# Interference stage: low halves moved from GpSimd to VectorE, with a new order of weights and splits

**Profiler page.** One profiled execution on the slowest core, in us unless ns is written; L12 is line 12 of the kernel. 1 busy time (PEld: TensorE's weight loads), 2 busy tenths in 40 slices (PEclk: granted clock), 3 DMA queues, 4 the chain that ended last, 5 costly groups with the idle time before them and its releaser, 6 DMA issues. The chain is left out here.

```text
span 3081.7 us, 38497 instructions
## 1 busy us (share of the span) xinstructions
PE 2857.4 (93%) x14416; PEld 2339.1 (76%) x14416; DVE 1317.8 (43%) x1653; ACT 1020.6 (33%) x1463; POOL 247.3 (8%) x273
## 2 busy tenths in 40 slices
PE   8999999998999999999889999999798987887677
PEld 7888888886888888888668888888677766665565
DVE  4222221226611163111155555555431498888643
ACT  3222221123511143111153333334333444434343
POOL 3300000001100010000100000000000211111000
PEclk9999999998999999999999999999899998898888
DMA  5222221222421242222131111111675211111130
GB/s 175 76 75 75 75 75 51 71 75 96 147 76 49 77 170 89 75 75 76 61 106 56 55 54 54 54 54 41 177 224 173 86 41 41 51 44 61 38 120 14
DMA packets 161834, 253.11 MB, mean 82 GB/s; under 512 B 14946, under 2 KB 80498, under 8 KB 161524
## 3 DMA queue, kind: packets, MB, share of 16 engines
q1 hardware_dynamic: 142932, 191.50, 20.3%
q0 software_dynamic: 18848, 60.91, 5.4%
HBM read 177.91 MB, written 74.45 MB: 82 GB/s over the span
## 5 line engine op out<-in xcount | busy, mean ns | idle before, releaser
L386 PE MATMUL enc_acc<-enc_src_hi,enc_w_hi 128*128 128x512 f32 x2176 | 851.1, 391 | 20.2 <-DVE enc_w_lo L280 12.5
L387 PE MATMUL enc_acc<-enc_src_lo,enc_w_hi 128*128 128x512 f32 x2176 | 848.7, 390 | 0.0
L390 PE MATMUL enc_acc<-enc_src_hi,enc_w_lo 128*128 128x512 f32 x2176 | 671.3, 390 | 0.0
L280 DVE TENSOR_TENSOR enc_w_lo<-enc_w_stage,enc_w_hi 128x512 fp32r<-128x512 f32 x272 | 187.9, 692 | 1032.5 <-ACT enc_w_hi L195 1032.5
L195 ACT ACTIVATE enc_w_hi<-enc_w_stage 128x512 fp32r<-128x512 f32 x272 | 172.3, 634 | 1067.5 <-PE enc_acc L390 1066.9
L386 PEld LDWEIGHTS enc_acc<-enc_src_hi,enc_w_hi 128*128 128x128 f32 x2176 | 409.8, 188 | 113.0 <-issue 10.2
L390 PEld LDWEIGHTS enc_acc<-enc_src_hi,enc_w_lo 128*128 128x128 f32 x2176 | 409.5, 188 | 85.4
L387 PEld LDWEIGHTS enc_acc<-enc_src_lo,enc_w_hi 128*128 128x128 f32 x2176 | 409.9, 188 | 84.4
L1519 PE MATMUL int_ps<-int_w_hi,int_a_hi 128*128 128x512 f32 x512 | 213.2, 416 | 75.3 <-POOL int_a_lo L1189 75.3
L769 PE MATMUL att_ps<-att_s_hi,att_w_hi 128*128 128x512 f32 x512 | 204.0, 398 | 25.0 <-DVE att_w_lo L645 24.3
L1520 PE MATMUL int_ps<-int_w_lo,int_a_hi 128*128 128x512 f32 x512 | 210.2, 411 | 0.0
(11 more groups left out here) (195 smaller groups left out, 3649.3 us busy)
## 6 DMA issues: line engine op xcount, KB each, us to landing
enc_w_stage<-w_enc SPq DMA_DIRECT2D x272, 256.0 KB, 2.6
pre<-enc_out_stage POOLq DMA_DIRECT2D x136, 256.0 KB, 2.4
enc_src_stage<-pre POOLq DMA_DIRECT2D x32, 512.0 KB, 3.7
att_stage<-pre SPq DMA_DIRECT2D x64, 256.0 KB, 4.5
mixed<-att_out_st SPq DMA_DIRECT2D x32, 512.0 KB, 3.1
out_stage<-mixed SPq DMA_DIRECT2D x128, 128.0 KB, 3.4
attn<-out_out_st SPq DMA_DIRECT2D x16, 1024.0 KB, 4.7
int_stage<-attn SPq DMA_DIRECT2D x32, 512.0 KB, 3.5
```

What stands on the lines that cost most here:

```text
L280: dve.tensor_tensor(w_lo[:, k % RING, :], w_stage[:, k % RING, :], w_hi[:, k % RING, :].bitcast(F32), ALU.subtract).then_inc(w_ready, 1)
L386: pe.matmul(acc[:, 2 * mt + h, :], hi, src_hi[:, k, cols], start=k == 0, stop=False)
L387: pe.matmul(acc[:, 2 * mt + h, :], hi, src_lo[:, k, cols], start=False, stop=False)
L390: last = pe.matmul(acc[:, 2 * mt + h, :], lo, src_hi[:, k, cols], start=False, stop=k == KT - 1)
```

**Starting point.**

| what | value |
|---|---|
| median of three runs | 3083.43 us |
| the profiled execution's own time, and its span | 3083.35 us, 3081.7 us |
| busy in the whole span: TensorE, VectorE, ScalarE, GpSimd | 2857.4, 1317.8, 1020.6, 247.3 us |
| TensorE's matmuls in the interference begin, end (tiles) | 2394.2 us, about 2836 us |
| two GpSimd low halves one chunk apart begin at | 2680.01 and 2739.53 us |

**Computes.**

```python
R = einsum('bnd,ned->bne', attn_r, int_Wr) - einsum('bnd,ned->bne', attn_i, int_Wi)
I = einsum('bnd,ned->bne', attn_r, int_Wi) + einsum('bnd,ned->bne', attn_i, int_Wr)
Ri, Ii = (R[:, :, None, :], I[:, :, None, :])
Rj, Ij = (R[:, None, :, :], I[:, None, :, :])
phase = arctan2(Ii * Rj - Ri * Ij, Ri * Rj + Ii * Ij)
f = cos(phase) * strength[..., None]
sup_r = einsum('bijd,bjd->bd', f, R)
sup_i = einsum('bijd,bjd->bd', f, I)
norm = sqrt(sum(sup_r ** 2 + sup_i ** 2, axis=-1, keepdims=True) + 1e-08)
sup_r, sup_i = sup_r / norm, sup_i / norm
mr = sup_r @ meas_Mr.T - sup_i @ meas_Mi.T
mi = sup_r @ meas_Mi.T + sup_i @ meas_Mr.T
```

**Change tried.** GpSimd makes no low halves any more; VectorE makes those of the token tiles and of the measurement's weights, at fixed places in its queue. A weighing waits for the count of begun weights at which its own target's weight is there (`BEGUN`), where it waited for all the weights begun up to its pair. VectorE forms pair 2 before it weighs pair 1. On ScalarE the weights of pairs 0, 1 and 3 begin earlier relative to the splits and inverses, and the splits of the next tiles come later.

```diff
@@ -1091,6 +1091,7 @@
             return new, 2 * p - new
 
         TERMS = before(N_PAIRS)[1]
+        BEGUN = (2, 2, 3, 4)
 
 
         def ahead(c, i):
@@ -1184,24 +1185,6 @@
                                     quarter[:, :].unsqueeze(1).broadcast_to([P, CHUNKS, NT * NT]),
                                     ALU.mult).then_inc(quarter_set, 1)
 
-            def split_attn(c, n):
-                pool.wait_ge(hi_done, staged(c, n))
-                nc.gpsimd.tensor_tensor(a_lo[:, n % 2, 0:2, :], stage[:, n % 2, :, :],
-                                        a_hi[:, n % 2, 0:2, :].bitcast(F32), ALU.subtract).then_inc(a_split, 1)
-
-            def split_meas(t):
-                pool.wait_ge(meas_hi, t + 1)
-                nc.gpsimd.tensor_tensor(m_of("lo", t), stage[:, t % 2, :, :], m_of("hi", t).bitcast(F32),
-                                        ALU.subtract).then_inc(meas_split, 1)
-
-            for n in range(NT):
-                split_attn(0, n)
-            with pool.Fori(1, CHUNKS) as c:
-                for n in range(NT):
-                    split_attn(c, n)
-            for t in range(2 * M_TILES):
-                split_meas(t)
-
         @block.scalar
         def _(act):
             act.sem_inc(free, NT)
@@ -1282,43 +1265,42 @@
                 if not first(c):
                     norm_squares(c - 1)
                 inverse(c, 2)
-                if exists(c, 0):
-                    split_hi(*ahead(c, 0))
                 act.wait_ge(strength_set, c + 1)
                 begin_weights(c, 0)
                 if not first(c):
                     norm_inverse(c - 1)
+                if exists(c, 0):
+                    split_hi(*ahead(c, 0))
                 take(c, 3)
                 if exists(c, 0):
                     split_neg(*ahead(c, 0))
+                if last:
+                    x_part(IM)
+                begin_weights(c, 1)
                 inverse(c, 3)
                 if not first(c):
                     scale_sup(c - 1)
                 if last:
-                    x_part(IM)
                     split_meas(2)
+                    negate()
                     split_meas(3)
                 if exists(c, 1):
                     split_hi(*ahead(c, 1))
-                begin_weights(c, 1)
-                if exists(c, 1):
                     split_neg(*ahead(c, 1))
-                if last:
-                    negate()
+                begin_weights(c, 3)
                 if exists(c, 2):
                     split_hi(*ahead(c, 2))
-                begin_weights(c, 3)
+                if not last:
+                    take(c + 1, 0)
                 if exists(c, 2):
                     split_neg(*ahead(c, 2))
                 if not last:
-                    take(c + 1, 0)
+                    take(c + 1, 1)
                     inverse(c + 1, 0)
-                    take(c + 1, 1)
-                    if exists(c, 3):
-                        split_hi(*ahead(c, 3))
                     inverse(c + 1, 1)
-                    if exists(c, 3):
-                        split_neg(*ahead(c, 3))
+                if exists(c, 3):
+                    split_hi(*ahead(c, 3))
+                    split_neg(*ahead(c, 3))
 
             split_hi(0, 0)
             split_neg(0, 0)
@@ -1374,6 +1356,16 @@
                 dve.tensor_tensor(unit[:, :, n, :], z[:, :, n, :],
                                   w[:, n, :].unsqueeze(1).broadcast_to([P, 2, D]), ALU.mult).then_inc(units, 1)
 
+            def split_lo(c, n):
+                dve.wait_ge(hi_done, staged(c, n))
+                dve.tensor_tensor(a_lo[:, n % 2, 0:2, :], stage[:, n % 2, :, :],
+                                  a_hi[:, n % 2, 0:2, :].bitcast(F32), ALU.subtract).then_inc(a_split, 1)
+
+            def split_meas(t):
+                dve.wait_ge(meas_hi, t + 1)
+                dve.tensor_tensor(m_of("lo", t), stage[:, t % 2, :, :], m_of("hi", t).bitcast(F32),
+                                  ALU.subtract).then_inc(meas_split, 1)
+
             def pair(c, p):
                 i, j = PAIRS[p]
                 done = N_PAIRS * c + p + 1
@@ -1394,11 +1386,11 @@
             def weigh(c, p):
 
                 dve.wait_ge(cosine, N_PAIRS * c + p + 1)
-                new, old = before(p + 1)[0], before(p)[1]
+                old = before(p)[1]
                 for a, b, is_first in terms(p):
                     if is_first:
                         continue
-                    dve.wait_ge(begun, NT * c + new)
+                    dve.wait_ge(begun, NT * c + BEGUN[b])
                     if old:
                         dve.wait_ge(weighted, TERMS * c + old)
                     dve.scalar_tensor_tensor(out=w[:, b, :], in0=f[:, p % 2, :], scalar=s_now[:, a, b:b + 1],
@@ -1446,21 +1438,31 @@
                 if not first(c):
                     norm_scale(c - 1)
                 unit_vector(c, 2)
+                if exists(c, 0):
+                    split_lo(*ahead(c, 0))
                 pair(c, 1)
                 if not first(c):
                     norm_refine(c - 1)
                 add_squares(c, 3)
+                if last:
+                    x_rest(IM)
+                pair(c, 2)
                 dve.wait_ge(strength_set, c + 1)
                 weigh(c, 1)
-                pair(c, 2)
                 weigh(c, 2)
+                if last:
+                    split_meas(2)
                 unit_vector(c, 3)
+                if exists(c, 1):
+                    split_lo(*ahead(c, 1))
                 if last:
-                    x_rest(IM)
+                    split_meas(3)
                 pair(c, 3)
                 pair(c, 4)
                 weigh(c, 3)
                 apply(c, 0, before(4)[1])
+                if exists(c, 2):
+                    split_lo(*ahead(c, 2))
                 weigh(c, 4)
                 apply(c, 1, before(5)[1])
                 if not last:
@@ -1468,23 +1470,31 @@
                 pair(c, 5)
                 weigh(c, 5)
                 if not last:
+                    add_squares(c + 1, 1)
                     unit_vector(c + 1, 0)
                 apply(c, 2, TERMS)
-                if not last:
-                    add_squares(c + 1, 1)
+                if exists(c, 3):
+                    split_lo(*ahead(c, 3))
                 apply(c, 3, TERMS)
 
+            for n in range(2):
+                split_lo(0, n)
             for t in range(W_LOADS):
                 dve.wait_ge(hi_done, t + 3)
                 dve.tensor_tensor(w3_lo[:, t, :, :], stage[:, t % 2, :, :], w3_hi[:, t, :, :].bitcast(F32),
                                   ALU.subtract).then_inc(w_split, 1)
             dve.wait_ge(quarter_set, 3)
-            add_squares(0, 0)
+            for n in range(2):
+                split_lo(0, n + 2)
+                add_squares(0, n)
             unit_vector(0, 0)
-            add_squares(0, 1)
+            split_lo(1, 0)
             chunk(0)
-            with dve.Fori(1, CHUNKS - 1) as c:
+            with dve.Fori(1, CHUNKS - 2) as c:
                 chunk(c)
+            chunk(CHUNKS - 2)
+            split_meas(0)
+            split_meas(1)
             x_rest(RE)
             chunk(CHUNKS - 1)
             norm_scale(CHUNKS - 1)
```

**Outcome.** The edit saved 1.6% of the run time.

The changed kernel takes 3032.85 us (median; 3031.8 to 3032.93) where the kernel before took 3083.14 us beside it: 50.3 us less, a ratio of 0.9836 with a 95% interval of 0.9819 to 0.9853. The forecast was 3041 us, a gain of 42.

The account below looks back on a forecast made before the run. VectorE's queue was taken as the bound: 7.0 - 4.9 + 4.7 = 6.8 us a chunk, about 41 us over six periods, plus perhaps 2 in the measurement, about 42 in total; predicted 3041 us, range 3032 to 3055.

Parts of the forecast that it names:

- What bounds the stage: Interference stage: VectorE's queue sets the pace, busy 52.30 us of a 59.50 us chunk, against 48.08 for TensorE's matmuls.
- That the low halves reach TensorE in time: Token tiles: low halves made by VectorE should arrive in time, each asked for while the tile before still runs.
- GpSimd's subtractions stretch VectorE's instructions, 7.0 us a chunk: VectorE's queue: four instructions stretched beside GpSimd subtractions return to normal length, saving 1.93 + 0.97 + 1.99 + 2.13 = 7.0 us a chunk.
- Four subtractions of VectorE's own, 4.9 us: VectorE's queue: four subtractions of 128x1024 taken over, about 1.23 us each, give back 4.9 us a chunk.
- The wait of 4.69 us for the weight of pair 1: VectorE's weighing of pair 1 waits for a weight it doesn't write; needing target 0 alone, it should lose this wait.
- Six equal periods: Chunk loop: six chunk periods, each 6.8 us shorter at about 52.8 us, give about 41 us.
- The seventh period yields nothing: Last chunks: almost no gain, as the first half's vectors load after the last tile's matmuls, a wait of 8.2 us.
- About 2 us in the measurement: Chunk 7: the imaginary remainder moves ahead, saving perhaps 2 us for the measurement's matmuls.
- The way to slower, VectorE stopping at each low half for ScalarE: VectorE's in-order queue: four waits for ScalarE's high halves, about 3 us each, 12 us a chunk, about 3119 us; slower 0.03.

**Why the prediction was right in direction and too small in size.**

The main cause of the 50.3 us is a shorter queue on VectorE, which paces a chunk: from 59.60 to 51.97 us on average. The runs split it into two causes that help each other. The wait of VectorE for a weight is gone by new orders and waits, which alone gave 27.4 us. And GpSimd no longer makes the low halves (what is left of a float32 behind its high half) and so no longer stretches VectorE's instructions: this gave 7.4 us alone and 23.0 on top of the other.

- **What bounds the stage.** The prediction took VectorE's queue as the bound. That held: after the change VectorE is busy 49.6 of 51.96 us of a chunk, and the measured terms of its queue, 7.0 - 4.3 + 4.7 = 7.4 us, make nearly all of the 7.63 gained (the other 0.2 is not taken apart). TensorE's granted clock rose too, from 0.89 to 0.99 of full speed in a chunk, but it is idle between tiles both before and after, so its speed doesn't set the period. That the low halves reach TensorE in time held in part: its first matmuls of the tiles waited 44.3 us for them in all, for 75.3 before.
- **GpSimd's subtractions stretch VectorE's instructions, 7.0 us a chunk.** The mechanism was right. With the low halves put back on GpSimd and all else of the change kept, the kernel took 3056.3 us, 23.5 us more than the changed kernel, and four VectorE instructions a chunk were 2.03 to 2.14 us longer. That is 8.3 us a chunk; in the old order one of the four subtractions fell partly into VectorE's wait and cost about 0.9 us only. So 7.0 was the right reading of the old order and too little for the new one. The Trainium skill, in "SBUF — State Buffer", section "SBUF: two separate sides", says that a GpSimd instruction that reads SBUF and a VectorE instruction with two SBUF inputs take a shared port pair by an exclusive lock, and that "the other fully blocks"; the trace agrees, as a product of 1.22 us that began 0.31 us after a GpSimd subtraction ended 1.09 us after it was done.
- **Four subtractions of VectorE's own, 4.9 us.** They add 1.02 to 1.13 us each, 4.3 a chunk: the instructions around a low half start that much further apart than in the kernel with the low halves on GpSimd. The term was taken from durations of 1.23 us, but most neighbours overlap by about 0.1 us, and two of the low halves stand ahead of an instruction that did not overlap with the one before it. With the low halves alone moved a chunk came to 56.84 us, 2.8 us less.
- **The wait of 4.69 us for the weight of pair 1.** The wait went, as forecast. But the reason given first, the new condition of the wait, isn't what removes it in this kernel: with the old condition put back the kernel took 3033.3 us, and nothing changed. The new order does it: ScalarE begins the weight ahead of an inverse, which the prediction asked for pair 2's sake, and pair 2 is formed first. The condition is another way to the same end: alone, in the kernel before, it gave 27.1 us, and the weighing of pair 2 then still waited 1.30 us. ScalarE's order is worth 10 us or more: with its old order the gain was 40.3 us.
- **Six equal periods.** This is the step that was mis-sized most. The prediction counted 6.8 us six times, 41 us, up to the beginning of chunk 6; 49.4 were measured there. Five periods gave 7.63 us each, 0.8 more than forecast. And chunk 1 began 11.2 us earlier, not 6.8, chiefly as the first chunk's wait had been 8.72 us: ScalarE's weight stood there behind a high half that waits for a tile still being multiplied. (The first period itself fell by 16.3 us; VectorE began it 5.1 us later.) The prediction read one chunk in the middle and took the first for its like.
- **The seventh period yields nothing.** Right: chunk 6 began 49.4 us earlier, chunk 7 49.0, and the wait for the loaded half was 8.6 us for 8.2.
- **About 2 us in the measurement.** The number was nearly met, from the beginning of chunk 7 to the end 1.6 us more were gained (50.6 - 49.0 by the spans), but in part by luck. The measurement's wait of 3.8 us for the imaginary remainder did go; its wait for the last low half of its weights, now in VectorE's queue, grew from 6.0 to 11.4 us. The waits were longer in sum, and the time came back as the same 180 matmuls took 42.6 us for 45.4: before, 12 of them ran between the two waits at a granted clock of 0.67.
- **The way to slower, VectorE stopping at each low half for ScalarE.** It didn't come in the loop: in a middle chunk the only wait left on VectorE that the timeline shows is 0.90 us, which was there before. It did come ahead of the loop: a low half waited 4.43 us there for ScalarE's high half, and VectorE began its first chunk 5.1 us later than before, 4.0 later than with the low halves on GpSimd.

The two causes are not additive. Measured beside one kernel before of 3083.7 us, the move alone gave 7.4 us, the orders and waits alone 27.4, both 50.4 (with the old condition). The 15.6 us between have two main sources. In each of five chunks the two together gave 7.63 us and by themselves 2.76 + 3.60 = 6.36, so 1.3 a chunk: a GpSimd subtraction that falls into a wait costs little, and without the wait it costs 2.1. And the move alone lost 11.3 us behind the sixth period, where both together gained 1.2: the low halves on VectorE stood behind the very wait, TensorE's third tile of chunk 7 started 4.6 us later, counted from chunk 6, than in the changed kernel, and the measurement then waited 16.2 us for its last low half, not 11.4. By the spans of the profiled executions the gap is 16.4 us: 6.4 from the five chunks and 11.5 from the end, less 1.5 in the first chunk. How much of the 11.3 belongs to the wait is not told apart from the imaginary remainder's old place, which that kernel had as well.

What stays open: the order of VectorE (pair 2 ahead of the weighing) and ScalarE's order were not tried one without the other under the old condition, so their parts of the vanished wait are not told apart. By the trace ScalarE's order alone might do: the weight is done at 2704.46 us, and VectorE has started all that stands ahead of the weighing in its old order by then. Nor was it tried to have the measurement's last low half earlier, which now holds TensorE for 11.4 us. That the end can be shorter is shown: with only the wait's condition changed, and the low halves on GpSimd, it took 286.6 us from chunk 6's beginning, for 290.3 in the changed kernel.

**What to carry to other kernels.**

Work given to a helper engine isn't free when it stops the engine that it should relieve: here a GpSimd subtraction cost VectorE 2.1 us, and doing the same itself lengthened its queue by 1.0 to 1.1. The Trainium skill warns of it in "Perfetto Trace Analysis", section "Optimizing Scalar/DVE Operations": moving work between these two engines might not help, as they share a read port; here, on this path, the trace agrees. Before such a move, take away the waits in the queue that gets the work, or the moved work inherits them: the move alone gave 7.4 us, and 23.0 once the wait was gone (50.4 - 27.4); some 6 us of the difference are the helper's higher price without the wait. And read the first and the last round of a loop by themselves, since their waits can have other causes.

**What was not expected.**

A subtraction of GpSimd costs VectorE nearly the same whatever it meets: 2.03, 2.09, 2.08 and 2.14 us on instructions of 0.69 to 1.22 us, most of GpSimd's own 2.40 to 2.85 us. One of 2.4 us cost about 0.9 us where it fell into a wait of VectorE. So the price of a helper depends on how idle its neighbour is, and grows when another change removes the idle time.
